# A token's two experts in one pass: rows listed once by the pair, in place of two passes over rows listed by one expert

## What was changed

Rows are listed once, in 28 lists, one for each pair of experts. A row carries the layer norm's factor and shift and the two scores in the order of the experts. One pass of 92 tiles (64 and 28) in 46 steps of 2 tiles multiplies each tile with both its experts: the tile is turned once, the scores come in at SiLU and at the product behind it, and the two down products add up in PSUM. GpSimd writes the result to token order at once. A list's last, short tile begins so early that it ends with the list, and rows that it repeats get a place out of bounds and aren't written; so the ends need no zeros, and only 128 rows ahead of each list are filled, once, during the first router. The table is worked out on 128 partitions, one for each tile, and turned by TensorE. TensorE's order is now up(k), turn_rows(k + 2), turn_hidden(k - 1), down(k - 2). The router compares 28 pairs for each token where it compared 2 x 8 experts; the same holds for the router in the attention stage.

```diff
-NTP = NT + E
-NTL = 2 * NTP
-NSP = NTP // TPB
-NST = 2 * NSP
-REGION = B * L + 2 * P
-
-
-ROW = DM + 6
-WIDE = DM + ROW
-NROWS = E * REGION
+PAIRS = E * (E - 1) // 2
+TS = 2
+NTP = NT + PAIRS
+NST = NTP // TS
+REGION = B * L + P
+
+
+ROW = DM + 5
+NROWS = PAIRS * REGION
+LEAD = 16
+GROUPS = [sum(E - 1 - b for b in range(a)) for a in range(E - 1)]
...
+        count, count_i, tiles, change, record = self.count, self.count_i, self.tiles, self.change, self.record
+        n = PAIRS + 1
+        dve.tensor_tensor(count[:], ends[:, 1:n], self.first_row[:], ALU.subtract).then_inc(step, 1)
         dve.wait_ge(step, 1)
         dve.tensor_scalar(count_i[:], count[:], P - 1.0, None, ALU.add).then_inc(step, 1)
...
+        for i in range(5):
+            if i > 0:
+                dve.wait_ge(step, 6 + i)
+            dve.tensor_tensor(tiles[i + 1][:, LEAD:], tiles[i][:, LEAD:], tiles[i][:, LEAD - (1 << i):LEAD + PAIRS - (1 << i)],
+                              ALU.add).then_inc(step, 1)
...
         dve.wait_ge(step, 14)
+        dve.tensor_tensor(self.start[:], record[:, 2:3], self.tile_row[:], ALU.add).then_inc(step, 1)
+        dve.wait_ge(step, 15)
+        dve.scalar_tensor_tensor(record[:, 2:3], record[:, 3:4], -float(P), self.start[:], ALU.add, ALU.min)\
+           .then_inc(recorded, 1)
+        dve.wait_ge(recorded, 1)
+        dve.tensor_tensor(self.again[:], self.start[:], record[:, 2:3], ALU.subtract).then_inc(step, 1)
+        dve.wait_ge(step, 16)
+        dve.tensor_scalar(self.spread[:], ident[:], self.again[:, 0:1], 1.0, ALU.mult, ALU.mult).then_inc(recorded, 1)
+
+    def turn(self, pe, place, room, ident, ones, recorded, turned):
+        pe.wait_ge(recorded, 1)
+        for r in range(3):
+            last = pe.transpose(place[0:1, r * P:(r + 1) * P], self.record[:, r:r + 1], ident[:])
+        last.then_inc(turned, 1)
+        pe.wait_ge(recorded, 2)
+        pe.matmul(room, ones[:], self.spread[:], start=True, stop=True, skip_group_check=True)\
+          .then_inc(turned, 1)
+
+    def take(self, dve, place, room, tab, turned, ready):
+        dve.wait_ge(turned, 1)
+        dve.tensor_copy(tab[0:1, 2 * P:], place[0:1, 2 * P:3 * P]).then_inc(ready, 1)
+        dve.tensor_copy(tab[0:1, 0:2 * P].rearrange("p (t e) -> p e t", e=2),
+                        place[0:1, 0:2 * P].rearrange("p (e t) -> p e t", e=2)).then_inc(ready, 1)
+        dve.wait_ge(turned, 2)
+        dve.scalar_tensor_tensor(self.late[:], room, -1.0, self.tile_no[:].broadcast_to([P, P]),
+                                 ALU.add, ALU.is_ge).then_inc(ready, 1)
+
+    def fill_pads(self, sp, lists, a, b, filled):
+
+        sp.dma_start(lists.rearrange("(e r) d -> r e d", r=REGION)[0:P, a:b],
+                     self.pad[:].unsqueeze(1).broadcast_to([P, b - a, ROW])).then_inc(filled, 16)
 
 
...
+        xs = flat[:, 0:2 * TS * DM].rearrange("p (k j d) -> p k j d", k=2, j=TS)
+        NW = 12
+        xw = [flat[:, 2 * TS * DM + k * TS * ROW:2 * TS * DM + (k + 1) * TS * ROW].rearrange("p (j d) -> p j d", j=TS)
+              for k in range(NW)]
+        xhi = sb("xhi", [P, 2, KC, TS * P], F32R)
+        xlo = sb("xlo", [P, 2, KC, TS * P], F32R)
+        to = sb("to", [P, NW, TS], I32)
+        sil = sb("sil", [P, TS, 2, HF])
+        hid = sb("hid", [P, 2, TS, 2, HF])
+        hhi = sb("hhi", [P, 2, TS * 2 * P], F32R)
+        hlo = sb("hlo", [P, 2, TS * 2 * P], F32R)
         if first_stage:
...
+                places = registers(2 * P + TS * k, 2 * P + TS * (k + 1), mybir.EngineType.SP, NROWS - P)
                 for j, r in enumerate(places):
+                    sp.dma_start(xw[k % NW][:, j], rows[bass.ds(r, P)])\
+                      .then_inc(row_loaded[k % NW] if k > 0 else first_loaded[j], 16)
 
...
+                sp.wait_ge(consts, CONSTS)
                 for m in range(4, NG):
+                    table.fill_pads(sp, rows, (m - 4) * PAIRS // 4, (m - 3) * PAIRS // 4, filled)
                     load_x(m)
-            if first_stage:
+                sp.wait_ge(filled, 16 * 4)
...
             def turn_rows(k):
+                if k == 1:
+                    pe.wait_ge(xs_vector, 1)
+                elif k > 1:
+                    pe.wait_ge(xs_ready, k - 1)
+                wait(pe, xhi_ready, k - 1)
+                wait(pe, xlo_ready, k - 1)
+                for j in range(TS):
                     if k == 0:
                         pe.wait_ge(xs_first, j + 1)
                     for q in range(KC):
+                        last = pe.transpose(tr[k % 2][:, q, j], xs[:, k % 2, j, q * P:(q + 1) * P], ident[:])
                 last.then_inc(tr_done, 1)
 
+            def up(k, experts):
+                wait(pe, hid_ready, k - 1)
                 pe.wait_ge(xhi_ready, k + 1)
                 pe.wait_ge(xlo_ready, k + 1)
                 if k == 0:
                     pe.wait_ge(w_lo, E)
+                for j in range(TS):
+                    for e in range(2):
+                        for t, (a, b) in enumerate(TERMS):
+                            for q in range(KC):
+                                last = pe.matmul(hp[k % 2][:, j, e], (xhi, xlo)[b][:, k % 2, q, j * P:(j + 1) * P],
+                                                 ws[:, bass.ds(experts[2 * j + e], 1), a, q].rearrange("p o d -> p (o d)"),
+                                                 start=(e == 0 and t == 0 and q == 0), stop=(t == 2 and q == KC - 1),
+                                                 skip_group_check=True)
                 last.then_inc(up_done, 1)
 
             def turn_hidden(k):
                 pe.wait_ge(hid_ready, k + 1)
                 wait(pe, hhi_ready, k)
                 wait(pe, hlo_ready, k)
+                for j in range(TS):
+                    for e in range(2):
+                        n = 2 * j + e
+                        last = pe.transpose(ht[:, n * P:(n + 1) * P], hid[:, k % 2, j, e], ident[:])
                 last.then_inc(hT_done, 1)
 
             def down(k, experts):
                 pe.wait_ge(hhi_ready, k + 1)
                 pe.wait_ge(hlo_ready, k + 1)
+                wait(pe, y_ready, k)
+                for j in range(TS):
+                    for e in range(2):
+                        n = 2 * j + e
+                        for t, (a, b) in enumerate(TERMS):
+                            last = pe.matmul(y[:, j * DM:(j + 1) * DM], (hhi, hlo)[b][:, k % 2, n * P:(n + 1) * P],
+                                             ws[:, bass.ds(experts[n], 1), a, 2].rearrange("p o d -> p (o d)"),
+                                             start=(n == 0 and t == 0), stop=(e == 1 and t == 2), skip_group_check=True)
+                last.then_inc(down_done, 1)
 
...
+            turn_rows(0)
+            turn_rows(1)
+            experts = []
+            for k in range(NST):
+                experts.append(registers(2 * TS * k, 2 * TS * (k + 1), mybir.EngineType.PE, E - 1))
+                up(k, experts[k])
+                if k + 2 < NST:
+                    turn_rows(k + 2)
+                if k >= 1:
+                    turn_hidden(k - 1)
+                if k >= 2:
+                    down(k - 2, experts[k - 2])
+            turn_hidden(NST - 1)
+            for k in range(NST - 2, NST):
+                down(k, experts[k])
 
...
+                dve.tensor_tensor(top[:], first[:], over(rank1), ALU.is_equal).then_inc(pick, 1)
                 dve.wait_ge(pick, n + 5)
...
+                dve.tensor_tensor(code[:], rank1, rank2, ALU.add).then_inc(pick, 1)
                 dve.wait_ge(pick, n + 11)
-                dve.tensor_tensor(upto2[:, :, GB:], choice, picked[:, :, GB - 1:2 * GB - 1], ALU.add).then_inc(pick, 1)
+                wait(dve, pos_done, m)
+                dve.tensor_tensor(choice, codes[:].unsqueeze(1).broadcast_to([P, GB, PAIRS]), over(code[:], PAIRS),
...
+                wait(dve, stored[k % NW], 16 * TS * (k // NW))
+                if k == 0 and first_stage:
+                    dve.wait_ge(tab_ready, 3)
+                dve.scalar_tensor_tensor(to[:, k % NW], table.late[:, TS * k:TS * (k + 1)], float(B * L),
+                                         xw[k % NW][:, :, DM], ALU.mult, ALU.add).then_inc(to_ready, 1)
 
...
             def hidden(k):
-                dve.wait_ge(sil_ready, k + 1)
                 wait(dve, hT_done, k - 1)
-                dve.tensor_tensor(hid[:, k % 2], hp[:, :, HF:], sil[:], ALU.mult).then_inc(hid_ready, 1)
+                for j in range(TS):
+                    dve.wait_ge(sil_ready, TS * k + j + 1)
+                    for e in range(2):
+                        last = dve.scalar_tensor_tensor(hid[:, k % 2, j, e], hp[k % 2][:, j, e, HF:],
+                                                        xw[k % NW][:, j, DM + 3 + e:DM + 4 + e], sil[:, j, e],
+                                                        ALU.mult, ALU.mult)
+                last.then_inc(hid_ready, 1)
 
...
             def results(k):
-                for h in range(2):
```

(215 more changed lines are left out.)

456 lines of the change are left out of this document (181 added, 275 removed).

## The computation

```python
def _L0_ffn_ref(x, gate_w, w1, w2, w3):        # x: 8192 tokens x 256, 8 experts, hidden 128
    scores = softmax(xf @ gate_w, axis=-1)
    top_scores, top_idx = top_k(scores, 2)
    scale = zeros((T, E)).at[arange(T)[:, None], top_idx].set(top_scores)
    xs = scale.T[:, :, None] * xf[None, :, :]
    h = silu(einsum('etd,edh->eth', xs, w1)) * einsum('etd,edh->eth', xs, w3)
    y = einsum('eth,ehd->etd', h, w2)
    return y.sum(axis=0)
x = L0_attn_x
x = x + 0.5 * _L0_ffn_ref(_layernorm(x), ...)
x = x + _L0_attn_ref(_layernorm(x), ...)
x = x + 0.5 * _L0_ffn_ref(_layernorm(x), ...)
```

## Where the time went without the edit

| what | before |
|---|---|
| median of 3 runs | 1471.43 us (1471.26 to 1478.09) |
| profiled execution, its own time | 1474.48 us |
| its span | 1472.7 us |
| busy: TensorE, VectorE, ScalarE, GpSimd | 88%, 75%, 60%, 60% |
| first mixture's products up (L525), first and last start | 117.4 and 351.4 us |
| of those, the last of pass 1 | 223.0 us |
| last product up of pass 1 in the second mixture | starts at 1325.2 us |
| VectorE busy from 20 to 60 us (router) | 36.6 of 40 us |
| one table (L138 to L176), second mixture | 1203.6 to 1211.1 us |
| writes to token order (L936), mean of one issue | 986 ns |
| DMA share, GB/s, 1260 to 1280 us (pass 1) | 0.88, 289 |

### Its profile

One profiled execution on the slowest core, in us unless ns is written; L12 is line 12 of the kernel. 1 busy time (PEld: TensorE's weight loads), 2 busy tenths in 40 slices (PEclk: granted clock), 3 DMA queues, 4 the chain that ended last, 5 costly groups with the idle time before them and its releaser, 6 DMA issues. The chain is left out here.

```text
span 1472.7 us, 47378 instructions
## 1 busy us (share of the span) xinstructions
PE 1292.3 (88%) x17084; PEld 1176.2 (80%) x17084; DVE 1104.4 (75%) x2928; ACT 880.3 (60%) x1836; POOL 889.2 (60%) x1579
## 2 busy tenths in 40 slices
PE   7859897996669999999999999999999738996996
PEld 7758896996558888887888888888888628996995
DVE  7885672674668888998998899998998467762764
ACT  4526561762357776767677677677676325752672
POOL 3762573467355657566776677676866551673567
PEclk9879999999689999999999999999999769999998
DMA  8648776682012221222222222223222377866782
GB/s 240 218 125 248 261 244 204 234 284 99 23 19 44 47 53 47 58 60 70 68 66 73 58 73 75 67 67 75 67 74 47 103 215 225 271 235 214 232 289 81
DMA packets 218577, 193.42 MB, mean 131 GB/s; under 512 B 105188, under 2 KB 182250, under 8 KB 218352
## 3 DMA queue, kind: packets, MB, share of 16 engines
q1 hardware_dynamic: 184800, 114.06, 28.8%
q0 software_dynamic: 24576, 67.94, 12.6%
q10 hardware_dynamic: 8976, 8.40, 1.9%
HBM read 102.63 MB, written 94.01 MB: 134 GB/s over the span
## 5 line engine op out<-in xcount | busy, mean ns | idle before, releaser
L1737 DVE SCALAR_TENSOR_TENSOR raw_w<-attn_raw,taps,raw_w 128x256 f32<-128x256 f32 x576 | 239.2, 482 | 4.7 <-ACT raw_w L2146 4.5
L525 PE MATMUL ffn_both<-ws,ffn_xhi 128*128 x1152 | 202.8, 287 | 3.9 <-DVE ffn_xlo L743 2.5
L525 PEld LDWEIGHTS ffn_both<-ws,ffn_xhi 128*128 128x128 f32 x1152 | 162.3, 189 | 6.9 <-issue 6.3
L2424 POOL TENSOR_TENSOR attn_inv<-attn_inv,attn_term 64x14 f32<-64x14 f32 (+6 forms) x448 | 137.7, 307 | 35.1
L1337 PE MATMUL attn_fr<-attn_xhi,wqkv 128*128 128x256 f32 x768 | 139.9, 291 | 4.1 <-ACT attn_bth L2153 2.4
L2421 POOL TENSOR_TENSOR attn_term<-attn_small,attn_inv 64x14 f32<-64x14 f32 (+6 forms) x448 | 123.0, 274 | 32.6
L2463 POOL TENSOR_TENSOR attn_factors<-attn_squared,attn_powers 128x10 f32<-128x10 f32 x28 | 55.2, 1970 | 120.9 <-DVE attn_squared L1835 120.9
L743 DVE TENSOR_TENSOR ffn_xlo<-ffn_both,ffn_xhi 128x1024 fp32r<-128x1024 f32 x72 | 88.1, 1224 | 51.4 <-ACT ffn_xhi L865 51.4
L548 PE MATMUL ffn_yb<-ws,ffn_hhi 128*128 x576 | 120.8, 293 | 6.2 <-DVE ffn_hlo L753 6.2
L1337 PEld LDWEIGHTS attn_fr<-attn_xhi,wqkv 128*128 128x128 f32 x768 | 110.2, 192 | 7.5 <-ACT attn_bth L2153 3.0
L525 PE MATMUL ffn_both<-ws,ffn_xlo 128*128 x576 | 115.7, 282 | 0.0
(11 more groups left out here) (342 smaller groups left out, 3857.9 us busy)
## 6 DMA issues: line engine op xcount, KB each, us to landing
ffn_xb<-second_rows SPq DMA_DIRECT2D x48, 259.0 KB, 4.6
ffn_more_rows<-second_rows SPq DMA_DIRECT2D x48, 259.0 KB
raw_w<-second_rows SPq DMA_DIRECT2D x40, 259.0 KB
ffn_more_rows<-first_rows SPq DMA_DIRECT2D x64, 131.0 KB, 2.3
attn_xin<-x_after_first ACTq DMA_DIRECT2D x32, 256.0 KB, 2.7
attn_xres<-x_after_first SPq DMA_DIRECT2D x32, 256.0 KB
x_after_attention<-attn_xres SPq DMA_DIRECT2D x32, 256.0 KB, 2.4
attn_xg<-x_after_attention SPq DMA_DIRECT2D x32, 256.0 KB, 3.3
```

The source lines that it names most:

```text
L525: last = pe.matmul(hp[:, j, :], (xhi, xlo)[b][:, k % 2, q, j * P:(j + 1) * P], ws[:, bass.ds(experts[j], 1), a, q].rearrange("p o d -> p ( ...
L1737: dve.scalar_tensor_tensor(acc[:, j, r], raw[:, j, r, :, tap:tap + P], taps[:, j, r, tap:tap + 1], acc[:, j, r], ALU.mult, ALU.add)\
L2424: pool.tensor_tensor(v[:, j + 1:, 0:j], v[:, j + 1:, 0:j], term[:, 0:k, 0:j], ALU.subtract)\
```

## Timing with the edit

The edit cost 0.93% of the run time.

The changed kernel takes 1489.49 us (median of 10 runs, 1484.06 to 1495.03) against 1476.08 us (10 runs, 1471.26 to 1483.12): a ratio of 1.0093, 95% interval 1.0071 to 1.0115, so 0.9% slower. The forecast of 1481 us stood on a median of 1471.43 us of three earlier runs of the kernel before; its +10 us compare with the +13.4 us between the two medians here.

A forecast was written before the change was run, and what follows sets the result against it. The prediction took TensorE to bound the mixture loops and VectorE to be nearly full in the first router. Its terms, +1 +7 +9 +6 -3 -10, sum to +10 us, or 1481 us, between 1463 and 1499.

The forecast's parts named there:

- the forecast side: Whole kernel: slower than before, chance 0.58, against 0.2 for faster and 0.22 for within 0.5%.
- A new step would be 5.16 us: Mixture loops: turning 2 tiles instead of 4 cuts a TensorE-bound step from 5.60 to 5.16 us; 46 steps replace 36.
- +1 and +7 us: Mixture loops: ten more steps against the removed second pass and drain, about +1 us in the first, +7 in the second.
- Wider masks in the first router would cost 9 us: First router, VectorE busy 36.6 of 40 us: masks of 224 columns, not 128, cost 1.2 us a group, +9 for 8.
- Table and fills would be shorter, -3 us in all: Table and end fills: both get shorter, saving about 3 us in all.
- Attention would grow by 6 us: Router inside attention: of the wider masks' cost, estimated at 1.2 us a group, +6 us is counted.
- The last stores in pairs would save 5 us in each mixture: Mixture tails: stores in pairs, not fours, cut 18 us behind the last product to about 13, -5 in each mixture.
- The way named to the other side: Attention hides its router's additions, first mixture's heads and tails shrink more: about 1462 us; chance of faster 0.2.

## Looking back

### Why the prediction was right, and where its terms were not

The time fell inside the forecast, on the forecast side: 1489.49 us where 1481 were forecast, and 13.4 us more than before by the medians, where 10 us were summed. That the total came so near is luck in part, as the terms show. The main cause of the slowdown is the first mixture's start, not its loops. In two profiles side by side on one chip, the first product up comes 16.5 us later (118.4 to 134.9 us), 12.4 us of it in the router and 4.1 between its last slots and that product, while the two loops together add 3.6 us, the two tails give back 8.3 us and attention is unchanged within 1 us: +11.0 us of span.

- *A new step would be 5.16 us, as TensorE turns fewer rows, and 46 of them would cost about what 36 old ones and the drain between two passes did.* Right. The trace shows steps of 5.17 us with no gap on TensorE. With ten steps of the second mixture left out, its loop fell from 232.1 or 233.0 us to 180.3, so each step costs 5.2 us, and what one pass saves is paid back for the 28 lists' part-filled tiles. The sum was +1 and +7 us; measured were -1.0 and +3.9 in one pair of profiles, -2.6 and +6.2 in the other. The sum counted every step in full; but the first two have nothing to multiply down yet (and the first no hidden values to turn), and before the last products up no rows are left to turn. In the second mixture these three steps took 3.3, 3.8 and 4.8 us and not 5.17, together 3.7 us less, so 232.1 us and not 235. DMA traffic was forecast to fall by about half, and in the loop it did (236 to 108 GB/s from 120 to 240 us); it gave no time, as TensorE bounds the loop.
- *Wider masks in the first router would cost 9 us.* The traces bear it out: undisturbed groups come 11.6 us apart where they came 10.6 us apart (six operations at 0.39 against 0.29 us, one at 0.39 against 0.22 and a few small ones): with the first group, which also builds the pair codes and ends about 2 us later, that is some 9 us. No run narrowed the masks of the first router alone, so this rests on the spacing. In the two pairs of profiles the last slots were late by 12.4 and 12.9 us. The rest are waits of VectorE for loads of x and for TensorE, which vary: in five more profiles of the changed first router the last slots stood between 103.9 and 106.9 us, 7 to 11 us behind the 96.4 and 97.3 of the kernel before. Placing the pads' fills behind the loads of x changed nothing (ratio 1.0096 against 1.0093), so it isn't their place that causes them; why they vary is open.
- *Table and fills would be shorter, -3 us in all.* This step failed, and in two ways. The table did shrink, from 7.5 to about 5.4 us, and the fills of the lists' ends are gone; but neither was what the first product waited for. Behind the last slots GpSimd issues eight stores, 1.26 us apart, and in the first mixture the row loads start 2.2 to 2.5 us behind the last of them, before the change as after it. In the second mixture, where no store was held up, the way from the last slots to the first product up took 22.9 and 22.6 us before and 22.5 and 22.4 after. And in the first mixture that way takes 25.2 us where it took 21.1: the last of the eight stores ends 6.0 us later, and the rest, with a first step of two tiles and not four, 1.9 us less. The shorter table lets VectorE begin its eight splits of the weights (7.0 us) while GpSimd still has four stores of the router's last group to issue. One of them then takes 7.7 us, where the others take 0.96. With the splits held until those stores had landed, the long store was gone and the way took 20.6 us: moving this one thing gave 4.7 us back. The collision itself costs the 6.7 us by which the store grew; the moved splits then hold up the first rows by 1.9 us. Before the change only the last two stores began within the splits, and they took 1.12 and 1.43 us.

The rows of the kernel before show that meeting; VectorE's timeline, and then GpSimd's:

```profile
103.80 7.03 DVE L720 TENSOR_TENSOR ws<-raw_w,ws 128x768 fp32r<-128x768 f32 x8
```

```profile
104.47 1.12 POOL L925 DMA_INDIRECT first_rows<-ffn_xb,ffn_slots  x1 [0.31 <-issue]
105.90 1.43 POOL L925 DMA_INDIRECT first_rows<-ffn_xb,ffn_slots  x1 [0.30 <-issue]
```

- *Attention would grow by 6 us.* This step failed. Side by side attention took 856.4 us before and 855.6 us after. The router's work there is spread over steps and, by the stage's time, hidden but for the last group, which takes 9.4 us from its first operation to GpSimd's first store where it took 8.1. With the masks in attention narrowed to their old width it took 853.4 us, within the spread of the changed code (851.3 to 855.6 us in six profiles). TensorE's granted clock there was 0.94 before and 0.95 to 0.96 after, so some growth may have been paid back by the clock; how much is open.
- *The last stores in pairs would save 5 us in each mixture.* Nearly right: 4.1 and 4.2 us.

The two wrong terms, some 7 us too many in attention and some 7 too few at the first mixture's head, nearly cancelled, and so did the smaller misses (in the pair on one chip 4.4 us too many in the loops, 3.4 too few in the router, and a gain 1.7 too large in the tails). That is luck: the total was better than its parts. The way named to the other side had attention hide its router's work, which it did, but also shorter heads, since the row loads would no longer wait for fills. These did not come: the loads waited for the stores, before as after.

With the splits behind the stores the kernel was still 0.58% slower than before (interval 0.35 to 0.82%): what is left is the first router's longer groups, the second mixture's loop and the splits' own 1.9 us, less what the tails give back.

### What to carry to other kernels

When rows are grouped by a finer key to save a pass, price the part-filled groups first: 28 lists in place of two times 8 made ten more steps of 5.2 us in each mixture and used up all that the second pass and its drain had cost. Work that is added to a phase in which one engine is busy without a break is paid in full, and the same work in a phase with slack can be hidden, as attention's time suggests here; so ask for each place separately. And before a shorter chain is counted as a gain, ask whether it is the one that ends last, and what will then run beside what: here a table that was ready 2 us sooner gained nothing, as eight stores of 1.26 us outlast it, and it set VectorE's splits against one of those stores, which grew by 6.7 us.

### What the runs showed of the hardware

A GpSimd indirect store that takes 0.96 us alone took 7.67 to 7.69 us in five profiles when it was issued 0.15 to 0.2 us behind the first of eight VectorE operations (128x768, both operands in SBUF, 7.02 us back to back), and ended 0.8 us after the last of them. When VectorE started after the stores, in two profiles, none took over 1.14 us. The Trainium skill, "SBUF — State Buffer", section "SBUF: two separate sides", says that VectorE and GpSimd share a port pair under an exclusive lock, which a VectorE operation with two SBUF inputs also takes against a GpSimd operation that reads SBUF, and that the loser blocks fully. That a store is held up agrees; but the section gives the lock for one instruction, which here takes 0.88 us, and the store was held over all eight. The two stores in the kernel before that were issued inside the same kind of block took 1.12 and 1.43 us in both profiles, 0.16 and 0.47 us more than alone, which is less than one of VectorE's operations. They began 0.7 and 2.1 us behind the first of the eight, and the long stores 0.15 to 0.2 us behind it; no run here shows whether that makes the difference.
